# The last layer's weights loaded and prepared beside the layer ahead of it

## The diff under test

`Weights.load` is split in `allocate` and `send`. Layer 3 becomes a class whose buffers are allocated ahead of layer 2; its three transfers are sent at layer 2's start, behind layer 2's own; what GpSimd makes of them (conv weights, mask, rotary tables) stands ahead of layer 2's attention. The mamba's pick table and decay rates are still made at layer 3's start. In the mamba of layers 1 and 3 the waits for weights, pick table and rates stand behind the yield, at the pieces that read them. The tables' work was at planned time 50 in layer 3's GpSimd order and is no longer there.

```diff
-        tile = c.buffer(ctx, self.name, list(self.dram.shape))
-        loaded = c.sem(ctx, self.name + "_loaded")
-        c.sp.dma_start(tile[:, :], self.dram).then_inc(loaded, 16)
-        return {name: tile[0:rows, at:at + cols] for name, (at, rows, cols) in self.place.items()}, loaded
+        found = self.allocate(ctx)
+        self.send()
+        return found
...
+    def pe_front(self, u, src_of):
...
-        hold.wait_ge(self.loaded, 16)
         for h in range(H):
             for part in range(self.taps // 2):
                 now = plan.front(u, plan.conv[h][part])
                 yield now
+                hold.wait_ge(self.loaded, 16)
+                src = src_of(u)
...
     def pe_b(self):
-        hold.wait_ge(self.set_up, self.all_set_up)
         for turn in range(self.units * TURNS):
...
             yield now
+            hold.wait_ge(self.set_up, self.all_set_up)
...
     def act_decays(self):
-        hold.wait_ge(self.rates_made, self.all_rates)
-        hold.wait_ge(self.set_up, self.all_set_up)
         for turn, h, i, now in self.items(self.plan.decay):
             yield now - h * (self.plan.item - 1.6)
+            hold.wait_ge(self.rates_made, self.all_rates)
+            hold.wait_ge(self.set_up, self.all_set_up)
...
-def layer2(c, x, xn, attn, x_loaded, attn_weights, ffn_weights):
+def layer2(c, x, xn, attn, attn_weights, ffn_weights, last):
+
     with ExitStack() as layer_ctx:
         w, loaded = attn_weights.load(layer_ctx)
         wf, ffn_loaded = ffn_weights.load(layer_ctx)
+        last.send()
         with ExitStack() as ctx:
             NormAll(c, ctx, x, xn)
             c.end_stage()
         with ExitStack() as ctx:
+            last.prepare()
             Attention2(c, ctx, xn, w, loaded, attn)
             c.end_stage()
...
-    def __init__(self, c, ctx, x, xn, w, loaded, setup, out, tables):
+    def __init__(self, c, ctx, x, xn, w, loaded, setup, out):
...
-        c.pe_hold.wait_ge(setup.conv_made, 1)
-        play(merged(mamba.pe(lambda u: self.normed[u % 2][:, :], lambda u: w["w_out"]), self.opening.pe(None),
+        play(merged(mamba.pe(self.mamba_input, lambda u: w["w_out"]), self.opening.pe(None),
...
-        play(merged(tables, mamba.pool(), self.opening.pool(), self.first.pool(), self.second.pool(), self.pool_residuals(),
+        play(merged(mamba.pool(), self.opening.pool(), self.first.pool(), self.second.pool(), self.pool_residuals(),
...
+    def mamba_input(self, u):
+        self.c.pe_hold.wait_ge(self.setup.conv_made, 1)
+        self.c.pe_hold.wait_ge(self.first.done, u + 1)
+        return self.normed[u % 2][:, :]
...
+class Layer3:
+    def __init__(self, c, ctx, front_ctx, attn_weights, ffn_weights, setup_weights):
...
+    def send(self):
+        for weights in self.weights:
+            weights.send()
+
+    def prepare(self):
+        self.setup.make(self.wf, self.ffn_loaded)
```

More of the change, by code:

```diff
@@ L170, in load, with allocate @@
     def load(self, ctx):
-        c = self.c
-        tile = c.buffer(ctx, self.name, list(self.dram.shape))
-        loaded = c.sem(ctx, self.name + "_loaded")
-        c.sp.dma_start(tile[:, :], self.dram).then_inc(loaded, 16)
-        return {name: tile[0:rows, at:at + cols] for name, (at, rows, cols) in self.place.items()}, loaded
+        found = self.allocate(ctx)
+        self.send()
+        return found
+    def allocate(self, ctx):
+        self.tile = self.c.buffer(ctx, self.name, list(self.dram.shape))
+        self.loaded = self.c.sem(ctx, self.name + "_loaded")
+        return {name: self.tile[0:rows, at:at + cols] for name, (at, rows, cols) in self.place.items()}, self.loaded
+    def send(self):
+        self.c.sp.dma_start(self.tile[:, :], self.dram).then_inc(self.loaded, 16)
 class Constants:
@@ L1103, in pe_fronts @@
         for u in range(self.units):
-            yield from self.pe_front(u, src(u))
-    def pe_front(self, u, src):
+            yield from self.pe_front(u, src)
+    def pe_front(self, u, src_of):
         c, pe, hold, w, H, slot, name = self.c, self.c.pe, self.c.pe_hold, self.w, self.halves, u % 2, self.name(u)
         plan, rows = self.plan, DT_AT + 8
-        hold.wait_ge(self.loaded, 16)
         for h in range(H):
@@ L2229 @@
 STEPS3 = (0.0, 2.0, 3.2, 5.0, 6.8, 7.8, 10.0, 12.2, 13.2)
-HIDDEN_PACE3, TABLES3 = 1.2, 50.0
+HIDDEN_PACE3 = 1.2
 MAKE_PACE3, WINDOW_PACE3, TURN_AFTER3, WEIGH_AFTER3 = 7.8, 6.5, 8.0, 11.6
@@ L2254, in __init__, with make @@
         self.conv_made = c.sem(ctx, "conv_made")
-    def make_conv(self):
+    def make(self, wf, ffn_loaded):
         pool, hold, w = self.c.pool, self.c.pool_hold, self.w
@@ L2262, in make_conv @@
             self.conv_made, 1)
-    def tables(self, wf, ffn_loaded):
-        pool, hold, w = self.c.pool, self.c.pool_hold, self.w
-        yield TABLES3
         pool.tensor_copy(self.mask[:, :], w["masks"])
@@ L2381 @@
 class Attention3:
-    def __init__(self, c, ctx, x, xn, w, loaded, setup, out, tables):
+    def __init__(self, c, ctx, x, xn, w, loaded, setup, out):
         self.c, self.x, self.xn, self.w, self.loaded, self.out = c, x, xn, w, loaded, out
+        self.setup = setup
         self.normed = [c.buffer(ctx, f"normed{s}", [P, SEQ]) for s in range(2)]
@@ L3016, in sp_values, with send, run @@
         sp.dma_start(between[0:WINDOW, 1:BLOCKS, :], v[WINDOW:P, 0:BLOCKS - 1, :]).then_inc(self.between_ready[s], 16)
[L3019 to L3022, removed]
+class Layer3:
+    def __init__(self, c, ctx, front_ctx, attn_weights, ffn_weights, setup_weights):
+        self.c, self.ctx, self.front_ctx = c, ctx, front_ctx
+        self.weights = attn_weights, setup_weights, ffn_weights
+        self.wf, self.ffn_loaded = ffn_weights.allocate(ctx)
+        self.mask = c.buffer(ctx, "mask16", [P, 2 * PAIRS3 * P], BF16)
+        self.w, self.loaded = attn_weights.allocate(front_ctx)
+        self.setup = Setup3(c, front_ctx, *setup_weights.allocate(front_ctx), self.mask)
+    def send(self):
+        for weights in self.weights:
+            weights.send()
+    def prepare(self):
+        self.setup.make(self.wf, self.ffn_loaded)
+    def run(self, x, xn, attn):
+        c = self.c
         with ExitStack() as ctx:
[L3024 to L3027, removed]
+            Attention3(c, ctx, x, xn, self.w, self.loaded, self.setup, attn)
+        self.front_ctx.close()
         c.end_stage()
@@ L3031, in layer3 @@
             engine.drain()
-        Ffn3(c, layer_ctx, x, xn, attn, wf, ffn_loaded, mask)
+        Ffn3(c, self.ctx, x, xn, attn, self.wf, self.ffn_loaded, self.mask)
         c.end_stage()
@@ L3180 @@
 PIECES = [layer0_pieces, layer1_pieces, layer2_pieces, layer3_pieces]
-LAYERS = [layer0, layer1, layer2, layer3]
+FIRST_LAYERS = [layer0, layer1]
 def program(nc, x_dram, weight_drams, out_dram, places):
@@ L3191, in program @@
         Constants(c)
-        for n, (layer, dram, place) in enumerate(zip(LAYERS, weight_drams, places)):
+        weights = [[Weights(c, f"weights{i}", *p) for i, p in enumerate(zip(*of_layer))]
+                   for of_layer in zip(weight_drams, places)]
+        for n, layer in enumerate(FIRST_LAYERS):
             c.prefix = f"layer{n}_"
-            layer(c, x, xn, attn, x_loaded, *[Weights(c, f"weights{i}", *p) for i, p in enumerate(zip(dram, place))])
+            layer(c, x, xn, attn, x_loaded, *weights[n])
+        with ExitStack() as last_ctx:
+            c.prefix = "layer3_"
+            last = Layer3(c, last_ctx, last_ctx.enter_context(ExitStack()), *weights[3])
+            c.prefix = "layer2_"
+            layer2(c, x, xn, attn, *weights[2], last)
+            c.prefix = "layer3_"
+            last.run(x, xn, attn)
         out_stored = c.sem(ctx, "out_stored")
```

## The computation

```python
xz = jnp.einsum('btd,ed->bte', x, in_proj_w)
xin, z = jnp.split(xz, 2, axis=-1)
xc = sum((xp[:, k:k + T, :] * conv_w[:, k] for k in range(D_CONV))) + conv_b
xc = jax.nn.silu(xc)
dbl = jnp.einsum('btd,ed->bte', xc, x_proj_w)
...
h = h * dA_t + dBx_t
y = jnp.einsum('bdn,bn->bd', h, C_t)
```

## Baseline

| what | us |
| --- | --- |
| median time | 3848.86 |
| the profiled execution's own time | 3850.03 |
| its span | 3848.7 |
| TensorE busy | 2985.7 (78%) |
| VectorE busy | 2551.1 (66%) |
| ScalarE busy | 2009.9 (52%) |
| GpSimd busy | 1582.9 (41%) |
| layer 2's attention, 2116 to 2260: GpSimd busy | 0 of 144 |
| layer 3's largest transfer (4147 KB), issue to landing | 12.4 |

### Profiler output for the unedited kernel

How to read it: one execution, slowest core, us unless ns; L and a number is a source line. 1 busy time by engine, 2 the same in 40 slices (tenths; PEclk the granted TensorE clock), 3 DMA queues, 4 the chain that set the end, 5 groups by cost and what they waited for, 6 DMA issues and landing times.

```text
span 3848.7 us, 42297 instructions
## 1 busy us (share of the span) xinstructions
PE 2985.7 (78%) x15540; PEld 1362.8 (35%) x15618; DVE 2551.1 (66%) x2891; ACT 2009.9 (52%) x3612; POOL 1582.9 (41%) x965
## 2 busy tenths in 40 slices
PE   5799989855577877787676786888877888888876
PEld 2233333421222323222223632333235555455544
DVE  3888824389998888888885232667746666666553
ACT  1566641154467677677664210666635556555544
POOL 2221101124566676665665002444434444444342
PEclk6899989866688878788877977888879999999998
DMA  3222100111121112211211001000000000000000
GB/s 84 46 41 47 28 2 0 52 44 25 33 56 38 36 37 50 48 31 33 48 32 33 1 0 67 22 22 22 22 10 20 13 17 20 11 20 20 11 20 23
DMA packets 79740, 114.43 MB, mean 30 GB/s; under 512 B 16271, under 2 KB 49423, under 8 KB 78107
## 3 DMA queue, kind: packets, MB, share of 16 engines
q1 hardware_dynamic: 68268, 103.06, 11.0%
q0 software_dynamic: 11264, 8.66, 1.7%
HBM read 37.70 MB, written 17.33 MB: 14 GB/s over the span
## 4 chain that ended last, share of the span: by engine, by line
PE 45%; DVE 26%; ACT 13%; issue 7%; POOL 6%; DMA 2%; SPq 1%; POOLq 0%; DVEq 0%; ACTq 0%
DVE layer_mamba_state L1345 8%; PE psum L1121 4%; DVE psum L1333 4%; PE psum L1194 3%; PE psum L2602 3%; ACT layer_mamba_decay L1271 2%; PE psum L783 2%; PE psum L2164 2%; PE psum L913 2%; PE psum L2673 2%; PE psum L2633 2%; DVE layer_peak L724 2%; POOL layer_qk L2994 2%; DVE layer_v_between L2886 1%; PE psum L1207 1%
## 5 line engine op out<-in xcount | busy, mean ns | idle before, releaser
L1374 POOL TENSOR_TENSOR layer_mamba_state<-layer_mamba_state,layer_mamba_c 128x1024 f32<-128x1024 f32 x320 | 780.8, 2450 | 524.1 <-DVE layer_mamba_state L1345 517.9
L1345 DVE TENSOR_TENSOR_SCAN layer_mamba_state<-layer_mamba_decay,psum 128x1024 f32<-128x1024 f32 x320 | 731.4, 2286 | 41.7 <-ACT layer_mamba_decay L1271 10.3
L1194 PE MATMUL psum<-layer_mamba_state,two_to_one 128*64 128x512 f32 x1280 | 440.5, 780 | 97.4 <-DVE layer_mamba_x L1362 86.8
L1271 ACT ACTIVATE layer_mamba_decay<-layer_mamba_delta_wide,layer_weights 128x511 f32<-128x511 f32 x640 | 415.9, 711 | 51.3 <-DVE layer_mamba_state L1345 37.5
L1333 DVE TENSOR_TENSOR psum<-psum,layer_mamba_u_wide 128x1024 f32<-128x1024 f32 x320 | 393.1, 1229 | 39.5 <-PE psum L1155 18.0
L724 DVE TENSOR_REDUCE layer_peak<-psum 128x2 f32<-128x1024 f32 x256 | 308.4, 1220 | 99.4 <-PE psum L695 94.9
L796 ACT ACTIVATE layer_exps<-psum 128x1024 f32<-128x1024 f32 x256 | 256.0, 1023 | 153.6 <-PE psum L763 153.6
L2793 ACT ACTIVATE layer_p<-psum,layer_stats 128x128 f32<-128x128 f32 x512 | 180.9, 369 | 137.0 <-DVE layer_stats L2915 136.8
L2999 POOL TENSOR_TENSOR layer_p<-layer_p,layer_stats 128x512 f32<-128x512 f32 x128 | 132.7, 1041 | 253.9 <-DVE layer_stats L2922 253.6
L1281 ACT ACTIVATE layer_mamba_c<-psum 128x512 f32<-128x512 f32 x192 | 113.0, 589 | 226.5 <-PE psum L1155 226.2
L2986 POOL TENSOR_TENSOR layer_qk<-layer_qk,layer_v_between 128x1024 f32<-128x1024 f32 x64 | 150.7, 2354 | 191.3 <-DVE layer_v_between L2886 189.4
(11 more groups left out here) (366 smaller groups left out, 6058.8 us busy)
## 6 DMA issues: line engine op xcount, KB each, us to landing
layer_mamba_delta_wide<-layer_mamba_delta SPq DMA_DIRECT2D x160, 128.0 KB, 2.3
layer_mamba_u_wide<-layer_mamba_work SPq DMA_DIRECT2D x160, 128.0 KB, 2.4
layer_v_between<-layer_v SPq DMA_DIRECT2D x16, 512.0 KB, 4.3
qk_dram<-layer_qk_parts SPq DMA_DIRECT2D x16, 384.0 KB, 2.9
layer_q_rows<-qk_dram SPq DMA_DIRECT2D x96, 64.0 KB
layer_k_rows<-qk_dram SPq DMA_DIRECT2D x96, 64.0 KB
layer_v_between<-layer_v SPq DMA_DIRECT2D x16, 384.0 KB, 5.6
layer_weights<-weights_dram SPq DMA_DIRECT2D x1, 4147.0 KB, 12.4
```

What stands on the lines that cost most here:

```text
L1194: e = pe.matmul(c.psum[j * HALF:(j + 1) * HALF, self.sum_banks[h], :], c.two_to_one[:, :], self.state[i % len(self.state)][:, j, :], start ...
L1271: e = act.activation(decay[:, j, 1:SEQ], self.delta_wide[h][:, j, 1:SEQ], ACT.Exp, scale=rates[:, rate:rate + 1])
L1345: dve.tensor_tensor_scan(state, decay, self.fill.rearrange("p j t -> p (j t)"), 0.0, ALU.mult, ALU.add).then_inc(self.scanned, 1)
L1374: pool.tensor_tensor(state, state, self.both(self.c_wide[turn % self.C_BUFFERS][:, :]), ALU.mult).then_inc(self.multiplied, 1)
```

## Expected

The prediction took the near-idle wait before the last layer's first matmul as the main cost, with layer 1's wait and the clock: 3848.9 - 22.1 - 2.1 - 1 = about 3823.7 us, predicted 3824, range 3815 to 3831.

## Measured

New time over old: 0.9943, so faster.

The changed kernel took 3823.14 us (median of four runs, 3822.59 to 3828.03) against 3846.76 us for the kernel before beside it (four runs, 3842.14 to 3849.15). The ratio is 0.9943, 95% interval 0.9926 to 0.9960, which is 21.9 us less, with an interval of 15.4 to 28.5 us. The profiled execution took 3828.03 us, its span is 3826.7 us, 22.0 us under the span of before.

What follows compares the result with a forecast made beforehand.

Steps and rivals of the forecast that it cites:

- The idle start of the last layer: Before layer 3's first matmul: waiting for weight transfers, conv weights and pick table leaves the path, 22.1 us less.
- Nothing lost to GpSimd's pick table beside the norm: Layer 3's start: the pick table (1.83 us) runs beside the norm, some 6 us before GpSimd is needed, costing nothing.
- Layer 1's wait for the pick table: Layer 1's stage start: gate matmuls no longer wait until 741.87 for a table they do not read, about 2.1 us less.
- The clock: Layer 3's opening, at granted 0.50 before: with less idle ahead, part of full clock kept, 1 us gained, possible 0 to 6.
- Nothing, or 2 us, lost in layer 2: Layer 2: some 11 us of GpSimd work and about 6 MB of transfers beside it cost 0 to 2 us.

## Afterwards

### Why the prediction was right, and where a step of it missed

The prediction was 3824 us with a range of 3815 to 3831; the kernel took 3823.14 us. The kernel is faster because the last layer's three weight transfers are now sent a layer earlier: the 16.77 us of their wait, in which the engines did almost nothing, and the building of conv weights and pick table behind them are gone from the path. Step by step:

**The idle start of the last layer, 22.1 us: right at the start, about 20 us at the layer's end.** The prediction took the wait for the transfers, the building of the conv weights and of the pick table off the path. That these are gone from it is the main cause of the gain. Before, the last layer's first matmul stood 22.27 us behind the clear of layer 2's semaphores, 16.77 us of it the weight transfers; after, it stands 0.06 us behind. With transfers and preparation early and every wait put back ahead of all pieces, the kernel took 3821.13 us, so these two make the gain by themselves. Which part of it the preparation would have without the moved waits was not run. With the waits moved and no transfer early, it took 3835.85 us: VectorE waited 19.26 us for a transfer instead. From layer 2's last matmul to layer 3's last norm four traces with late transfers and waits ahead in layer 3 took 466.4 to 466.8 us, three with early transfers 446.0 to 446.7 us: 20.3 us less in the mean.

**Nothing lost to GpSimd's pick table beside the norm: right.** GpSimd was idle for 3.81 us ahead of the norm's first power, its first instruction in the norm. Even with the building of the conv weights put back in front of it, 1.52 us were left, and the last layer was no longer (446.1 against 446.7 us). So the preparation beside layer 2 is no part of the gain once the waits stand at their pieces.

**Layer 1's wait for the pick table, 2.1 us: about right in the mean, but not clear of the spread.** The prediction says that the gate matmuls "read neither"; the timeline has them read the layer's weights, which had landed, but not the pick table, so the term stands. Layer 1's stage took 1339.4 us in the mean of three traces with the wait ahead and 1337.5 us in the mean of four with it at its piece; the nearest two are 0.1 us apart. With the pick table built three times over it took 1344.4 us in one trace, and the first scan came 3.5 us or more later than in any other, which shows that the wait is on the path. With the waits moved in layer 1 alone the whole time was 0.9997 of before, interval 0.9988 to 1.0007: the term is too small to be shown by the whole times.

**The clock, 1 us gained from a possible 0 to 6: wrong in sign, with 2.4 us lost by the twelfth scan.** The prediction read that the opening ran at 0.50 after the idle stretch, and let part of the full clock be kept with only 4 us of idle ahead. Busy time by stretch, the changed kernel's opening:

```profile
2354.40:2380.50 26.10, 16.43 (x54) 11.33 (x55) 3.50 (x5) 3.79 (x9) 5.17 (x11) 0.57 0.00 1
```

and the same 26 us of work before:

```profile
2379.00:2405.00 26.00, 16.26 (x53) 10.99 (x54) 3.49 (x5) 3.40 (x7) 4.75 (x6) 0.57 0.00 1
```

The clock was 0.57 in both, with 25.88 us of idle ahead or with 3.65, and the first pair of mean matmuls already took 2.07 us (2.04 before). So the opening began at the half clock here too, and in both kernels TensorE, busy in short groups for 16.4 of 26 us, was granted the full clock for only a short piece of it. Next to none of the forecast gain came: the first conv matmul stands 26.2 us behind the first mean matmul, where it stood 26.4 us behind it before. The Trainium skill, in "TensorE: Matmul & The Clock Gate", section "HAM oscillation — how this bites in real kernels", says of a loop that waits for a transfer between its groups of matmuls that the engine falls back to half clock in each wait, so that each group begins slow. The trace agrees for the group behind the 3.65 us; the waits within the opening are for other engines and take 0.78 to 1.58 us.

Then the clock took some of the gain back. Four conv matmuls behind the opening took 3.62 us at a granted 0.50, instead of 2.60 us at 0.72 in the kernel before, because the rise to full speed (1.00, 2.4 GHz) fell at another piece. Of the 22.2 us at the first matmul 21.0 were left at the first scan. At the twelfth it was 19.8; from there to the layer's end the distance held within 0.1 us, but for one scan. Of that second loss 1 us falls between the eleventh and the twelfth scan. Busy time in the same 10 us ahead of it, changed kernel:

```profile
2449.70:2459.70 10.00, 10.00 (x32) 4.06 (x31) 9.43 (x8) 4.53 (x8) 5.02 (x3) 0.84 0.00 0
```

and before:

```profile
2472.00:2482.00 10.00, 9.72 (x34) 3.80 (x33) 8.65 (x7) 4.30 (x8) 5.03 (x3) 1.00 0.03 8
```

Four matmuls there that sum the scan's states took 1.98 us, and 1.08 us before. TensorE so came about 1 us later, against the scans, to the matmuls that spread a norm's scale over the partitions. VectorE went on without a wait in the kernel before; now it waited for them right behind the eleventh scan:

```profile
2463.79 0.75 DVE L2374 SCALAR_TENSOR_TENSOR layer_normed<-layer_normed,layer_weights,psum 128x512 f32<-128x512 f32 x1 [1.12 <-PE psum L2337]
```

**Nothing, or 2 us, lost in layer 2: right, with 0.** The transfers ran at 439 GB/s beside a norm that stayed 20.9 us long, and the attention stretch, with 8.44 us of GpSimd's work in it (the prediction had put some 11), took 149.1 us before, 148.9 us after. The Trainium skill, "DMA: Bandwidth & Descriptors", section "Rules for kernel authors", advises issuing a transfer early and waiting for its semaphore late. The traces agree on the first half: early issue gave 20.3 us in the last layer. The late wait gave 6.6 us there without the early issue, and nothing on top of it (446.0 us with the waits ahead, 446.1 and 446.7 us with the waits at their pieces).

The 3.5 us that the changed kernel's profile shows more in layer 2's feed-forward part (96.4 against 92.9 us between its first and last expert matmul) are not the change's. Busy time by stretch there, changed kernel:

```profile
2250.00:2260.00 10.00, 9.65 (x17) 2.73 (x16) 2.66 (x4) 2.35 (x3) 0.00 (x0) 0.50 0.00 0
2260.00:2270.00 10.00, 10.00 (x19) 2.65 (x18) 3.43 (x6) 0.00 (x0) 0.00 (x0) 0.74 0.00 0
```

and before:

```profile
2256.00:2266.00 10.00, 9.65 (x19) 2.74 (x16) 3.12 (x5) 2.15 (x3) 0.00 (x0) 0.63 0.00 0
2266.00:2276.00 10.00, 10.00 (x24) 3.10 (x23) 4.46 (x8) 0.60 (x1) 1.15 (x1) 1.00 0.00 0
```

The clock rose later in that one execution; two further kernels with the same early transfers took 92.9 and 93.0 us.

**The sum.** By the means of the traces it is 20.3 + 1.9 = 22.2 us, which fits the ratio's 21.9 us (15.4 to 28.5). The prediction took off 25.2 us from 3848.9; the kernel before, measured anew beside the changed one, was at 3846.76 us, so an error of some 3 us in the terms was partly met by one of 2 us in the start. That the forecast came within 1 us is in part luck.

What stays open: why the clock's rise falls at one piece or another was not tried. Two traces with early transfers that began the norm with the stage led the kernel before by 22.2 us at the first matmul and by 19.8 us at the twelfth scan; the one whose norm began 2.2 us later led by 20.1 us and then by 20.2 us.

### What to carry to other kernels

Look for stretches in which every engine is idle but the transfers, and move the issue, not only the wait: the wait alone gains what can run without the data, and the next engine's wait takes its place. Once the data is early, check whether the preparation on a side engine ends before its first use by the path; here it had 1.5 us to spare, and moving it away brought nothing. A wait ahead of a merged order delays pieces that do not read what it waits for, but what it costs is judged over several traces: with a clock that moves between two levels, 2 us at the start of a stage can be gone a few matmuls later.

### What the runs showed that was not expected

- Code that no kernel here changed varies by most of the spread of the runs. Layer 1's second stage began between 733.19 and 740.98 us in eight profiled executions, a spread of 7.8 us. Nineteen runs of the kernel before spread over 10.4 us.
- A TensorE that started 2.2 us later reached the twelfth scan 0.4 us earlier, since its matmuls met the full clock sooner: four conv matmuls took 2.39 us instead of 3.62.
- 6.4 MB of weight transfers (4147, 1344 and 786 KB beside layer 2's own) at 439 GB/s into SBUF cost a norm stage with TensorE at work for 15.96 of 16 us nothing that the trace shows.
